# Shorter chains between the stages, and identity products in three norms, in a four-layer graph network on eight cores

## The chip, the cores and the metric

The kernel runs on one Trainium2 chip, on all eight cores at once; each core computes one batch element by itself, and the cores exchange nothing. The metric is the device time in microseconds of the slowest core. A core has TensorE (PE, products, which it writes to PSUM), VectorE (DVE), ScalarE (ACT), GpSimd (POOL) and SyncE (SP, here only the issuer of DMAs). Each engine works through its own instructions in order and waits on semaphores for the others.

## The reference

The input x is 8 x 1024 x 64, and adj is one 1024 x 1024 matrix of a sparse graph with normalized rows. Four layers follow one another, each as `x = layernorm(x + layer(x))`:

```python
# L0: Chebyshev orders of adj, K = 3, weights made per node from a 16-wide embedding
As = [I, A, 2 * (A @ A) - I]
out = einsum('bnki,nkio->bno', einsum('knm,bmc->bnkc', stack(As), x), w) + b   # w = einsum('nd,dkio->nkio', embedding, weight)
# L1: twice z = relu((A @ z) @ weights[i])
# L2: 8 attention heads of 128, then one output pass of 64
h = x @ W; s = einsum('bnd,bmd->bnm', h, h) * graph
a = softmax(where(s == 0, -1e16, s), axis=2); a @ h + b; leaky_relu
# L3: hypergraph attention with 64 hyperedges
alpha = softmax(where(H.T > 0, leaky_relu(h @ a_node, 0.2), -1e9)); agg = alpha @ h
all_he = elu(beta * h[:, None] + (1 - beta) * agg[:, :, None])    # 64 hyperedges x 1024 nodes x 64
g = einsum('bne,benf->bnf', coefs1, all_he)                       # and a gated mix of g with a diffusion
```

The layer norm subtracts the mean over the 64 features and divides by the root of the variance plus 1e-5. Everything is in fp32.

## The kernel before

The 1024 nodes are eight chunks of 128 rows (NC = 8). x lives in one SBUF tile `xn` of 128 x 8 x 64, which each stage reads and writes. Four PSUM tiles of 128 x 1024 are shared by all stages: `wide[0]`, `wide[1]`, `pair` and `spare`. The stages are written one after the other as blocks. A block holds one list of instructions per engine; at its end all engines meet before the next block starts. Within a block the order on each engine is the order in which the code is written, and semaphores tie the engines together; there is no planner.

*Node weight convolution* (`node_weight_convolution`, block of lines 83 to 191). SP issues all loads in one queue: x, the transposed adj in eight chunks, the weights, the embedding `emb`, then the constants of all later stages and the rows of adj. TensorE diffuses x (line 46, `diffuse`, 32 products of 512 columns in pairs on column halves of the array), turns the result, and gets it back as `cheb1` from two half copies of ScalarE (line 162) and VectorE (line 175). It then waits for the weights and the embedding, multiplies order 0 with the weights (line 116, `times_weights`), diffuses `cheb1` into the second product (line 46), and goes on with order 1 and order 2; order 2 waits for VectorE's `cheb2T` (line 177). For each pair j of chunks there are 24 such products into two PSUM tiles y. VectorE multiplies each 128 x 1024 tile with the embedding (line 186) and sums over its 16 entries (line 188), chunk by chunk, and adds the sums to x (line 191).

*Norm* (`layer_norm`, lines 309 to 358, called four times with the tags _0 to _3). On VectorE: sum, subtract the mean (semaphore `centred`), sum of squares after ScalarE's Square (`step` 2), the variance, ScalarE's Sqrt, reciprocal, one Newton step, product with x. ScalarE loads its Sqrt table at the start. In norm 0 TensorE also computes the Gram matrices of the heads (line 289), in norm 2 it spreads the reciprocal degrees (line 301), and ScalarE reads these (lines 294 and 306) at its end.

*Relu diffusion* (`relu_diffusion`): twice a diffusion of 32 products, a copy, and a product with a 64 x 64 weight.

*After norm 1 and after norm 2* a block of its own (`retire_semaphores`, line 1212) clears and frees the semaphores in use on GpSimd.

*Attention input* (`turn_input`, lines 708 to 736, a block of its own): ScalarE loads the Exp table, TensorE turns x into `wide[0]` (line 730), ScalarE copies it to `xt_halves` (line 718), TensorE doubles it onto all partitions by products with `fold_twice` (line 734), ScalarE and VectorE copy the halves of `xt` (lines 720 and 725).

*Attention* (`attention_pass`, once for the eight heads and once for the output): the block of the heads begins with the first keys (line 501, a product of the Gram matrix with `xt_halves`), a copy (line 585), and the scores of four chunks (line 426). Then 64 steps of turned probabilities (438), values (451) and scores on TensorE; scaling with adj (613), filling (620) and subtracting the maximum (625) on VectorE; Exp (546) and copies (557) on ScalarE.

*Hypergraph attention* (`hypergraph_attention`): a front of logits, alpha, aggregates and gates, then a loop over 32 pairs of hyperedges e. In it TensorE spreads rows (902), VectorE forms the gated product (1114), ScalarE makes Relu and Exp (1011, 1013), GpSimd adds the two (1059, semaphore `u_done`), VectorE multiplies with the coefficients (1168), and TensorE adds up (911). The stage ends with g (1173), a small attention between g and the diffusion (971 to 1188), and norm 3.

## Time and profile before

| | us |
|---|---|
| median of 3 runs | 529.85 (529.81 to 530.16) |
| the profiled execution | 528.38 |
| its span, slowest core (core 0) | 526.6 |
| its spans, all cores | 523.2 to 526.6 |
| mean granted clock of TensorE, all cores | 0.93 to 0.939 |
| busy in the span: PE, DVE, ACT, POOL | 439.0, 379.8, 282.3, 92.7 |

The span runs from a core's first to its last instruction; the profiled execution's own time holds a little more around it. Times in the rows are microseconds from the start of the span. PE is TensorE's products and PEld its weight loads. The granted clock is a share of 2.4 GHz, and 0.50 is the lower of its two levels. A plain fp32 product appears as two records and one transpose as one, so x16 in a row of line 289 is eight products.

### The profile page before, as it was taken

The page shows a single profiled execution, that of the slowest core. Times are in us where ns is not written, and L with a number is a line of the kernel's source. Part 1 is how long each engine was busy: PE and PEld are TensorE (multiplying, and loading weights), DVE is VectorE, ACT ScalarE, POOL GpSimd, SP SyncE. Part 2 cuts the span into 40 slices and gives each one's busy share as a digit, 9 for nine tenths or more (in the row PEclk, how much of TensorE's full clock was granted, in tenths as well). Part 3 has the DMA queues.
Part 4 walks back from the last instruction along what each step waited for, and adds up shares of the span by engine and source line. Part 5 has one row for each costly group of instructions (what it writes and reads, how often), then busy time and mean ns, then how long its engine had stood idle before and what let it go on. Part 6 is the DMA issues. An engine that isn't in the chain of part 4 may idle for free. (4 is left out here: it accounts for less than half of the span.)

```text
span 526.6 us, 6616 instructions; the slowest of 8 cores (523.2 to 526.6 us)
## 1 busy us (share of the span) xinstructions
PE 439.0 (83%) x2478; PEld 213.9 (41%) x2478; DVE 379.8 (72%) x510; ACT 282.3 (54%) x431; POOL 92.7 (18%) x53
## 2 busy tenths in 40 slices
PE   4589587478999999999999999967839789999981
PEld 1224233134545545454545555624623432343321
DVE  0007966289987979888888989149464799999954
ACT  1000011347776767767676777517632396989921
POOL 1000000000000000000000000000012367889940
PEclk9879979599999999999999999998977899999985
DMA  7979100140000000000000000000005000000000
GB/s 218 252 135 303 63 7 0 37 123 1 1 1 1 1 1 0 2 2 0 1 1 0 1 2 0 1 1 0 1 12 150 0 1 0 1 1 1 0 1 20
DMA packets 13615, 17.70 MB, mean 34 GB/s; under 512 B 8960, under 2 KB 10240, under 8 KB 13456
## 3 DMA queue, kind: packets, MB, share of 16 engines
q1 hardware_dynamic: 13584, 17.28, 12.1%
q8 instruction: 20, 0.33, 0.3%
q14 instruction: 11, 0.09, 0.1%
HBM read 17.02 MB, written 0.26 MB: 33 GB/s over the span
## 5 line engine op out<-in xcount | busy, mean ns | idle before, releaser
L613 DVE TENSOR_TENSOR l_scaled_scores<-wide,adj_rows 128x1024 f32<-128x1024 f32 x72 | 88.0, 1222 | 20.5 <-PE wide L426 19.9
L546 ACT ACTIVATE l_probs<-l_probs,l_neg_max 128x1024 f32<-128x1024 f32 x72 | 82.8, 1150 | 33.4 <-DVE l_neg_max L625 33.4
L557 ACT ACTIVATE l_probs_t<-pair 128x512 f32<-128x512 f32 x144 | 77.8, 592 | 31.6 <-PE pair L438 31.4
L438 PE MATMUL pair<-ident,l_probs 128*128 128x128 f32 x576 | 78.9, 280 | 15.8 <-ACT l_probs_t L557 7.2
L625 DVE CUSTOM_DVE_ANT_0 l_probs<-l_scaled_scores,l_probs 128x1024 f32<-128x1024 f32 x72 | 87.7, 1218 | 0.1
L438 PEld LDWEIGHTS pair<-ident,l_probs 128*128 128x128 f32 x576 | 62.1, 141 | 55.6 <-ACT l_probs L546 30.4
L426 PE MATMUL wide<-l_keys,l_xt 64*128 64x512 f32 x256 | 73.2, 652 | 0.7 <-ACT l_keys L585 0.7
L451 PE MATMUL spare<-l_probs_t,xn 128*64 128x256 f32 x480 | 65.0, 392 | 0.0
L620 DVE TENSOR_SCALAR l_probs<-l_scaled_scores 128x1024 f32<-128x1024 f32 x72 | 53.1, 738 | 7.7 <-PE pair L438 7.6
L451 PEld LDWEIGHTS spare<-l_probs_t,xn 128*64 128x64 f32 x480 | 29.1, 136 | 47.6 <-issue 33.7
L1114 DVE SCALAR_TENSOR_TENSOR adj_rows<-l_hT,l_agg_e,wide 128x1024 f32<-128x1024 f32 x32 | 40.8, 1278 | 2.4 <-PE wide L902 1.7
L1011 ACT ACTIVATE adj_rows<-adj_rows,l_nagg_e 128x1024 f32<-128x1024 f32 x32 | 36.7, 1146 | 8.2 <-DVE adj_rows L1114 7.8
L705 POOL TENSOR_TENSOR l_h2t<-l_h2t,l_mix_part 128x512 f32<-128x512 f32 x6 | 7.6, 1270 | 165.5 <-ACT l_mix_part L581 165.5
L330 ACT ACT_TABLE_LOAD x4 | 5.1, 1283 | 53.3 <-PEq L83 40.1
L1059 POOL TENSOR_TENSOR adj_rows<-adj_rows,l_leaky 128x1024 f32<-128x1024 f32 x11 | 26.8, 2432 | 9.2 <-ACT l_leaky L1013 8.0
L1059 POOL TENSOR_TENSOR adj_rows<-adj_rows,l_masked 128x1024 f32<-128x1024 f32 x11 | 26.2, 2386 | 6.7 <-ACT l_masked L1013 5.2
L426 PEld LDWEIGHTS wide<-l_keys,l_xt 64*128 64x128 f32 x256 | 19.9, 189 | 17.7 <-issue 14.9
L902 PE MATMUL wide<-l_beta_s,l_pick 128*128 128x512 f32 x64 | 23.5, 455 | 3.2 <-DVE adj_rows L1114 2.7
L902 PE MATMUL wide<-l_c_s,l_pick 128*128 128x512 f32 x64 | 23.2, 443 | 2.9 <-DVE l_beta_tanh L1168 1.3
L1059 POOL TENSOR_TENSOR adj_rows<-adj_rows,l_alphaT 128x1024 f32<-128x1024 f32 x10 | 23.9, 2390 | 4.1 <-DVE l_beta_tanh L1168 1.4
L902 PEld LDWEIGHTS wide<-l_beta_s,l_pick 128*128 128x128 f32 x64 | 10.2, 196 | 27.3 <-DVE adj_rows L1114 22.1
L1168 DVE TENSOR_TENSOR l_weighted<-adj_rows,wide 128x1024 f32<-128x1024 f32 x16 | 19.5, 1217 | 2.4 <-POOL adj_rows L1059 1.1
(261 smaller groups left out, 534.1 us busy)
## 6 DMA issues: line engine op xcount, KB each, us to landing
adjT<-in_adjT SPq DMA_DIRECT2D x8, 512.0 KB, 10.0
adj_rows<-in_adj SPq DMA_DIRECT2D x8, 512.0 KB, 9.7
adjT_early<-in_adjT SPq DMA_DIRECT2D x1, 2048.0 KB, 9.8
l_adjT_late<-in_adjT SPq DMA_DIRECT2D x1, 2048.0 KB, 9.8
l_w_raw<-in_weight SPq DMA_DIRECT2D x2, 768.0 KB, 18.4
l_whT<-in_WhT SPq DMA_DIRECT2D x2, 256.0 KB, 20.0
l_wh<-in_Wh SPq DMA_DIRECT2D x2, 256.0 KB, 4.7
l_maskT<-in_HT SPq DMA_DIRECT2D x2, 256.0 KB, 3.9
```

The lines of the kernel that those rows point to most:

```text
L426: last = nc.tensor.matmul(half_of(k.wide[q % 2], h), a.xt[tile_of(h), c % 2, (c // 2) * P:(c // 2 + 1) * P], keys(i)[tile_of(h), :], start ...
L438: last = nc.tensor.transpose(k.pair[:, mc * P:(mc + 1) * P], a.probs[q % 3][:, mc * P:(mc + 1) * P], k.ident[:, :])
L451: last = nc.tensor.matmul(ctx_bank(n)[tile_of(t), g * 2 * P:(g + 1) * 2 * P], values(block), a.probs_t[g][:, block, t * 2 * P:(t + 1) * 2 ...
L546: nc.scalar.activation(a.probs[q % 3][:, :], a.probs[q % 3][:, :], ACT.Exp, bias=a.neg_max[:, col:col + 1], scale=-1.0, accum_out=a.sums[: ...
L557: nc.scalar.activation(a.probs_t[n % 2][:, h * G:(h + 1) * G, turned_columns(c)], turned_block[:, h * G:(h + 1) * G, :], ACT.Copy).then_in ...
L613: nc.vector.tensor_tensor(by_parity(a.scaled_scores[q % 2][:, :]), by_parity(k.wide[q % 2][:, :]), adj_by_parity(q % NC), ALU.mult).then_i ...
L620: nc.vector.tensor_scalar(a.probs[q % 3][:, :], a.scaled_scores[q % 2][:, :], 0.0, MASKED, ALU.is_equal, ALU.mult).then_inc(filled, 1)
L625: nc.vector.tensor_tensor_reduce(out=a.probs[q % 3][:, :], in0=a.scaled_scores[q % 2][:, :], in1=a.probs[q % 3][:, :], scale=-1.0, scalar= ...
L902: last = nc.tensor.matmul(half(rows_of[kind, e], h), both, half(src, h), start=True, stop=True)
L1011: nc.scalar.activation(r_t[e % 3], w_t[e % 3], ACT.Relu, bias=nagg_e[:, e:e + 1], scale=-1.0).then_inc(r_done, 1)
L1059: nc.gpsimd.tensor_tensor(u_t[e % 2], r_t[e % 3], e_t[e % 3], ALU.add).then_inc(u_done, 1)
L1114: nc.vector.scalar_tensor_tensor(out=w_t[e % 3], in0=hT[:, :], scalar=agg_e[:, e:e + 1], in1=rows_of["beta", e][:, :], op0=ALU.subtract, o ...
```

## The change

Six things are changed.

1. In the node weight convolution TensorE does the second diffusion ahead of the weights of order 0, directly behind the two half copies. The weights of orders 0 and 1 follow together.
2. For the last pair of chunks (j = 3) TensorE does all three orders for one column half and then for the other, with a semaphore after each; VectorE multiplies and sums in halves of 512 elements, so that two pairs of instructions of 1024 become four pairs of 512.
3. `layer_norm` gets `busy`: so many products of the identity with itself into `wide[0]`, the first number at the start (behind the products of the norm, where it has any), the second behind `centred`, the third behind `step` 2. Norm 0 has (0, 0, 4), norm 1 (5, 4, 4), norm 2 (1, 4, 4), norm 3 none.
4. The semaphores used so far are cleared on GpSimd inside norms 1 and 2; the two blocks for it are gone. In these two norms ScalarE loads the Exp table behind its Sqrt; in norm 2 that is ahead of the copy of the degrees. The load of Exp at the start of the hypergraph stage is gone.
5. `turn_input` and its block are gone. The block of the heads begins with the four transposes of x, now laid over both banks of `wide[0]`; ScalarE and VectorE copy a half each; TensorE doubles the chunks of even number onto both partition halves by products with the identity (eight products of 64 x 128), computes the first keys, and doubles the chunks of odd number. The scores wait for the copies of `xt`, one by ScalarE and one by VectorE.
6. In the loop over hyperedges VectorE adds the last pair's sum (e = 31) itself, ahead of its product for e = 30; GpSimd does the 31 before.

```diff
+def keep_busy(nc, k, count):
+    for _ in range(count):
+        nc.tensor.matmul(k.wide[0][:, 0:P], k.ident[:, :], k.ident[:, :], start=True, stop=True)
...
-                def times_weights(j, orders):
+                def times_weights(j, orders, parts=range(CH)):
                     for i in orders:
-                        for col in range(CH):
+                        for col in parts:
...
                 last.then_inc(cheb1_turned, 1)
+                pe.wait_ge(cheb1_act, 1)
+                pe.wait_ge(cheb1_dve, 1)
+                diffuse(nc, k, cheb1, prod[1], range(NC)).then_inc(prod_ready, 1)
                 pe.wait_ge(w_loaded, 16 * 3)
                 pe.wait_ge(xT_act, 1)
                 pe.wait_ge(xT_dve, 1)
                 pe.wait_ge(bias_added, 1)
-                times_weights(0, (0,))
-                pe.wait_ge(cheb1_act, 1)
-                pe.wait_ge(cheb1_dve, 1)
-                diffuse(nc, k, cheb1, prod[1], range(NC)).then_inc(prod_ready, 1)
-                times_weights(0, (1,))
+                times_weights(0, (0, 1))
                 pe.wait_ge(cheb2T_ready, 1)
                 times_weights(0, (2,)).then_inc(y_ready, 1)
-                for j in range(1, G):
+                for j in range(1, G - 1):
...
+                pe.wait_ge(y_read, 2 * (G - 2))
+                for col in range(CH):
+                    times_weights(G - 1, range(K), (col,)).then_inc(y_ready, 1)
...
-                for c in range(NC):
+                for c in range(NC - 2):
...
+                for n in range(2 * CH):
+                    col, t = divmod(n, 2)
+                    c, own = NC - 2 + t, slice(col * O // CH, (col + 1) * O // CH)
+                    emb_b = emb_sb[:, c, :].unsqueeze(1).broadcast_to([P, O // CH, D])
+                    if t == 0:
+                        dve.wait_ge(y_ready, G + col)
+                    dve.wait_ge(summed_ready, NC - 3 + n)
+                    nc.vector.tensor_tensor(weighted[t][:, own, :], y[(G - 1) % 2][t][:, col * 512:(col + 1) * 512].rearrange("p (o d) -> p o d", d=D), emb_b, ALU.mult).then_inc(y_read, 1)
+                    dve.wait_ge(y_read, NC - 1 + n)
+                    nc.vector.reduce_sum(summed[:, c, own], weighted[t][:, own, :], axis=AX_X).then_inc(summed_ready, 1)
...
-def layer_norm(nc, k, tag, products=None, read_products=None):
+def layer_norm(nc, k, tag, products=None, read_products=None, retired=(), then_exp=False, busy=(0, 0, 0)):
...
+            @block.tensor
+            def _(pe):
+                if products is not None:
                     products(nc, k, pe).then_inc(in_psum, 1)
+                keep_busy(nc, k, busy[0])
+                if busy[1]:
+                    pe.wait_ge(centred, 1)
+                    keep_busy(nc, k, busy[1])
+                if busy[2]:
+                    pe.wait_ge(step, 2)
+                    keep_busy(nc, k, busy[2])
...
                 nc.scalar.activation(std[:, :], var[:, :], ACT.Sqrt).then_inc(std_ready, 1)
+                if then_exp:
+                    nc.scalar.preload_act_table(ACT.Exp)
                 if products is not None:
...
+            if retired:
+                @block.gpsimd
+                def _(pool):
+                    nc.clear_and_free_semaphores(retired)
...
+            def double_input(t):
+
+                for c in range(t, NC, 2):
+                    for half in range(2):
+                        last = nc.tensor.matmul(k.wide[1][tile_of(half), t * H2 + c // 2 * P:t * H2 + (c // 2 + 1) * P], k.xn[:, c, 0, :], k.ident[:, :], start=True, stop=True)
+                last.then_inc(input_doubled, 1)
+
             if not out:
+                for j in range(G):
+                    last = nc.tensor.transpose(k.wide[0][:, j // 2 * H2 + j % 2 * P:j // 2 * H2 + (j % 2 + 1) * P], k.xn[:, 2 * j:2 * j + 2, 0, :].rearrange("p c f -> p (c f)"), k.ident[:, :])
+                last.then_inc(input_turned, 1)
+                double_input(0)
+                pe.wait_ge(halves_act, 1)
+                pe.wait_ge(halves_dve, 1)
                 nc.tensor.matmul(k.bank_m, a.gram[:, 0, :], a.xt_halves[:, :], start=True, stop=True).then_inc(first_keys, 1)
+                double_input(1)
+                pe.wait_ge(xt_act, 1)
             for q in range(4):
+                if q == 1 and not out:
+                    pe.wait_ge(xt_dve, 1)
                 scores(q)
...
             if not out:
+                act.wait_ge(input_turned, 1)
+                nc.scalar.activation(a.xt_halves[:, 0:H2 // 2], k.wide[0][:, 0:H2 // 2], ACT.Copy).then_inc(halves_act, 1)
+                act.wait_ge(input_doubled, 1)
+                nc.scalar.activation(a.xt[:, 0, :], k.wide[1][:, 0:H2], ACT.Copy).then_inc(xt_act, 1)
                 act.wait_ge(first_keys, 1)
...
+            if not out:
+                dve.wait_ge(input_turned, 1)
+                nc.vector.tensor_copy(a.xt_halves[:, H2 // 2:H2], k.wide[0][:, H2:H2 + H2 // 2]).then_inc(halves_dve, 1)
+                dve.wait_ge(input_doubled, 2)
+                nc.vector.tensor_copy(a.xt[:, 1, :], k.wide[1][:, H2:N]).then_inc(xt_dve, 1)
             scaled_scores(0)
...
-        turn_input(nc, k, a)
...
-                nc.scalar.preload_act_table(ACT.Exp)
                 act.wait_ge(turned, 1)
...
-                for e in range(EP):
+                for e in range(EP - 1):
                     pool.wait_ge(e_done, e + 1)
...
-                    dve.wait_ge(u_done, e + 1)
+                    if e == EP - 2:
+                        dve.wait_ge(e_done, EP)
+                        dve.wait_ge(p_done, EP - 2)
+                        nc.vector.tensor_tensor(u_t[(EP - 1) % 2], r_t[(EP - 1) % 3], e_t[(EP - 1) % 3], ALU.add).then_inc(last_u_done, 1)
+                    if e == EP - 1:
+                        dve.wait_ge(last_u_done, 1)
+                    else:
+                        dve.wait_ge(u_done, e + 1)
...
-            layer_norm(nc, k, "_0", head_grams, upper_grams)
+            layer_norm(nc, k, "_0", head_grams, upper_grams, busy=(0, 0, 4))
             relu_diffusion(nc, k, net_params)
-        layer_norm(nc, k, "_1")
-        retire_semaphores()
+        layer_norm(nc, k, "_1", retired=retired_semaphores(), then_exp=True, busy=(5, 4, 4))
...
-        layer_norm(nc, k, "_2", spread_degrees, copy_degrees)
-        retire_semaphores()
+        layer_norm(nc, k, "_2", spread_degrees, copy_degrees, retired=retired_semaphores(), then_exp=True, busy=(1, 4, 4))
```

## Rows read from the trace of the kernel before

**Rows 1.** The head of the page: spans of the cores.
```profile
span 526.6 us, 6616 instructions; the slowest of 8 cores (523.2 to 526.6 us)
```

**Rows 2.** Stretches, core 0: length, busy (records) by engine, clock, DMA share, GB/s.
```profile
113.00:325.00 212.00, 203.21 (x1337) 108.14 (x1337) 186.13 (x257) 151.94 (x266) 6.96 (x6) 1.00 0.00 1
426.00:504.00 78.00, 73.53 (x266) 26.53 (x268) 72.83 (x64) 66.01 (x62) 69.25 (x30) 1.00 0.00 1
```

**Rows 3.** Timeline, first weights: start, duration, engine, line, tiles, count, idle before.
```profile
23.86 0.43 DVE L175 COPY l_cheb<-pair 128x256 f32<-128x256 f32 x1 [8.35 <-PE pair L137]
28.21 3.79 PE L116 MATMUL wide<-l_w_raw,l_cheb0T 64*128 64x512 f32 x8 [4.39 <-DMA l_emb<-in_emb]
41.12 1.88 PE L116 MATMUL wide<-l_w_raw,l_cheb2T 64*128 64x512 f32 x8
```

**Rows 4.** Timeline, the last sums of the node weight convolution.
```profile
58.51 1.23 DVE L186 TENSOR_TENSOR l_weighted<-pair,l_emb 128x1024 f32<-128x1024 f32 x1 [0.28 <-PE spare L116]
59.77 1.22 DVE L188 TENSOR_REDUCE l_summed<-l_weighted 128x64 f32<-128x1024 f32 x1
60.90 1.22 DVE L186 TENSOR_TENSOR l_weighted<-spare,l_emb 128x1024 f32<-128x1024 f32 x1
63.41 0.69 DVE L191 TENSOR_TENSOR xn<-l_x_biased,l_summed 128x512 f32<-128x512 f32 x1
```

**Rows 5.** Timeline, norm 0 and the start of the stage behind it.
```profile
64.42 3.75 PE L289 MATMUL pair<-l_whT 128*128 128x128 f32 x16 [5.96 <-PEq L83]
68.53 0.69 DVE L358 TENSOR_TENSOR xn<-xn,ln_rstd 128x512 f32<-128x512 f32 x1
69.54 9.11 PE L46 MATMUL wide<-adjT,xn 128*64 128x512 f32 x32 [1.37 <-PEq L322]
```

**Rows 6.** Stretches of core 0, columns as in rows 2.
```profile
28.20:31.90 3.70, 3.69 (x8) 1.19 (x8) 0.00 (x0) 0.00 (x0) 0.00 (x0) 0.50 0.93 207
69.50:73.30 3.80, 3.76 (x10) 1.41 (x12) 3.59 (x7) 0.00 (x0) 0.29 (x1) 0.50 0.11 24
91.20:97.10 5.90, 0.00 (x0) 0.00 (x0) 3.63 (x9) 2.12 (x3) 0.00 (x0) 0.50 0.00 0
97.10:102.20 5.10, 3.16 (x8) 1.24 (x9) 0.69 (x1) 2.48 (x3) 0.00 (x0) 0.50 0.00 0
```

**Rows 7.** A stretch of core 1: length, PE busy, clock, DMA share, GB/s.
```profile
69.50:73.50 4.00, 2.46 (x13) 0.94 0.06 14
```

**Rows 8.** Timeline, from norm 1 to the first scores.
```profile
94.27 0.21 ACT L334 ACTIVATE ln_std<-ln_var 128x8 f32<-128x8 f32 x1 [0.96 <-DVE ln_var L347]
95.35 0.69 DVE L358 TENSOR_TENSOR xn<-xn,ln_rstd 128x512 f32<-128x512 f32 x1
97.13 1.28 ACT L716 ACT_TABLE_LOAD   x1 [2.65 <-PEq L1212]
98.43 0.60 ACT L718 ACTIVATE l_xt_halves<-wide 128x512 f32<-128x512 f32 x1
104.94 3.38 PE L426 MATMUL wide<-l_keys,l_xt 64*128 64x512 f32 x8 [0.69 <-ACT l_keys L585]
107.07 1.23 DVE L613 TENSOR_TENSOR l_scaled_scores<-wide,adj_rows 128x1024 f32<-128x1024 f32 x1 [5.17 <-PE wide L426]
```

**Rows 9.** Timeline, norm 2 and the front of the hypergraph stage.
```profile
395.13 2.08 PE L846 MATMUL spare<-l_xt,l_w_raw 64*128 64x512 f32 x4 [1.02 <-DVE l_xt L1067]
403.09 1.09 PE L864 MATMUL wide<-ident,l_alpha 128*128 128x128 f32 x8
405.06 1.09 PE L871 MATMUL wide<-l_alphaT,xn 128*64 128x128 f32 x16 [0.65 <-DVE l_alphaT L1081]
```

**Rows 10.** Timeline, the last products of the loop and the tail.
```profile
506.87 1.22 DVE L1168 TENSOR_TENSOR l_weighted<-adj_rows,wide 128x1024 f32<-128x1024 f32 x1 [1.10 <-POOL adj_rows L1059]
514.17 1.85 PE L980 MATMUL spare<-l_cols,l_alpha 128*128 128x1 f32 x8
```

**Rows 11.** The same end of the tail on core 2.
```profile
511.62 1.03 PE L980 MATMUL spare<-l_cols,l_alpha 128*128 128x1 f32 x8
```

44 lines of the change are left out of this document (8 added, 36 removed).

## The prediction

> **What bounds the kernel now.** I read the spans of the eight cores first: 523.2 to 526.6 us, so the last core sets the time but none is far off [rows 1]. The profiled execution took 528.38 us around a span of 526.6, 1.5 us under the median of 529.85; I take differences from its trace and subtract them from the median. The chain of waits is no help, since it reaches back only to the last norm. Busy time by stretches says more. In the attention heads TensorE is busy for 203 of 212 us at full granted clock, and in the hyperedge loop TensorE and VectorE for 73 of 78 each [rows 2]. The change leaves the inside of both loops alone, but for the last sum, so whatever is won before them moves them as a block. The seams are different: there one engine works, the rest wait, and TensorE's granted clock is at 0.50, the lower of its two levels (1.2 GHz) [rows 6]. So I read the timeline across each seam and ask which wait ends last.
>
> **Diffusion ahead of the weights.** Both halves of cheb1 are out of PSUM at 24.29 (23.86 + 0.43). TensorE then idles until 28.21, because it waits for the embedding's DMA before the order-0 weights, and the second diffusion, which needs none of that, is queued behind them, from 31.93 on [rows 3]. Moved ahead it starts at 24.33: 3.9 us of work less on the far side of the wait. The weights come after it, long landed. Its 32 products took 7.5 us where they stood (31.93 to 39.38), so it ends after 31.8 and 28.21 is covered, and VectorE's cheb2 (0.69) hides behind orders 0 and 1 (two times 1.9 at full clock). What it can lose: the first 8 products took 3.69 at half clock [rows 6], 8 later ones 1.88 [rows 3], and the slow stretch may be a little longer from the new start. On the other side, a core whose clock is still at its upper level at 24.3 has no gap left in which it could fall. Between -4.4 and -2.5; I take **-3.6**.
>
> **Last sums in column halves.** Two multiply and reduce pairs of 1024 become four of 512, on VectorE, which is on the path here. An instruction on 1024 elements takes 1.22 and one on 512 takes 0.69 [rows 4, 5], so each of the four that are split grows by 2 x 0.69 - 1.22 = 0.16, 0.64 in all. By starts: a step that needs the one before starts 0.04 after its end, one that doesn't 0.09 ahead of it [rows 4]. That makes 4 x 0.73 + 3 x 0.60 + 0.73 = 5.45 from the first product to the final addition, against 4.90 (58.51 to 63.41). In return VectorE need not wait for the last columns of TensorE at 58.5: it follows its own sum from about 58.13. So 63.58 instead of 63.41: **+0.2**, between -0.3 and +0.7.
>
> **Norm 0, four identity products.** They stand behind the eight head products, which end at 68.17. A plain 128x128 product on 128 columns took 3.75 / 8 = 0.47 at half clock [rows 5]; at full clock I take half of it. So TensorE ends between 69.1 and 70.05, against VectorE's 69.22: the block ends 0 to 0.8 later, say 0.5. What it buys: TensorE is without a gap from 64.42 on, where it idled from 68.17 to 69.54. The diffusion behind it ran 3.8 us at 0.50 on core 0 [rows 6], so up to 1.9 us comes back. On core 1 the clock was already 0.94 there [rows 7]: nothing to win. **-1.2** for core 0, between -1.9 and +0.8.
>
> **Norm 1, semaphores, attention input.** Four edits with one answer, from the norm's end at 96.04 (95.35 + 0.69) to the first scores at 104.94 [rows 8]. (a) The block that frees semaphores goes: 97.13 - 96.04 = 1.09 stood where the boundary behind norm 0 takes 0.3 (69.22 to the first product at 69.54 [rows 5]), so -0.8; POOL is idle in the norm and hides it. (b) The Exp table load (1.28) runs behind the Sqrt, 94.48 to 95.76, under VectorE's tail. (c) Transposes, copy, doubling by fold_twice, two copies, a block boundary and the keys product become transposes, four doubling pairs beside the two half copies (0.42), the keys product, and the other pairs beside the keys' copy (0.60). At full clock TensorE needs 0.6 + 1.0 + 1.1 + 1.0 = 3.7, from half the 1.09 of the transposes, the eight products of 1.09 [rows 9] and half of the 2.04 of the keys product; no copy is late. At half clock it is about 7.3, against 7.8 before. (d) The scores in front of the first VectorE product took 2.1 and take 1.2. With (a), the first product starts at 96.37 + 4.9 = 101.3 instead of 107.07: -5.8 warm. All cold it is only -1.3, and the thirteen identity products (6.1 at 0.47, from 91.2) then run to 97.3, 1.3 past the norm: 0 in all. Do they hold the clock? Core 0 was at 0.50 all the way from 91.2 to 102.2 and beyond, with nothing on TensorE in the norm [rows 6]; now it works 60% of the norm if fast and all of it if slow, and after some microseconds of work without a gap the clock rose each time (behind the slow stretches of rows 6 at 28.2 and 69.5). I expect most cores fast and the unlucky ones to lose up to 2 us. **-5.0**, between -5.8 and 0.
>
> **Norm 2 and the front of the hyperedge stage.** The load of Exp now stands ahead of the degrees' copy on ScalarE: 390.41 + 1.28 + 0.58 = 392.3 against VectorE's 391.97, +0.3. The identity products behind the degrees' eight run to 391.8 if the clock rises on the way and to 393.3 if it doesn't: I take 392.6. The freed block gives -0.8. The stage opens at 392.8, about as before (392.99). Its gain is the clock, at 0.50 until past 400. VectorE's mask (1.27) keeps the feature copy until 394.8, so the transposes win nothing; the two logit products take 1.05 instead of 2.08 [rows 9], and VectorE's and ScalarE's chain behind them moves 1.2. On TensorE the features, the gates and two message chunks then no longer stand in front of the transposes of alpha, which started at 403.09 though alpha was ready at 402.28; now 401.1 [rows 9]. **-2.0**, between -2.5 and +0.5 (cold: 1.3 past the norm, 0.8 back).
>
> A rule speaks against the hidden loads. The load of Exp ahead of the attention ran 1.28, from 97.13 to 98.41, and the next activation started at 98.43 [rows 8]. The Trainium skill (ScalarE: Activation LUTs, What ACT_TABLE_LOAD costs) puts a drain of about 1.38 us on top of a load; by that, an estimate, the copy in norm 2 would end near 393.7. The trace shows no such time behind the load.
>
> **Last sum on VectorE.** POOL's last two sums run 502.14 to 506.84, and VectorE waits 1.26 for the one and 1.10 for the other [rows 10]. The last exponential ends at 503.15; VectorE is free at 503.29, adds in 1.22 to 504.55, when POOL's other sum ends too (504.51); the last products follow at 504.6 and 505.7. So 506.9 instead of 508.09; TensorE's sums follow. **-1.1**, between -1.2 and 0.
>
> **Tail.** TensorE stood idle 1.24 us before its last sum and 0.79 after it, and then core 0's clock fell: the tail from g to the last kappa product took 6.06, where core 2 at 0.99 took 3.98; its last four products ran 1.03 instead of 1.85 [rows 10, 11]. The first gap, 506.91 to 508.15, shrinks to 0.1. Core 0 can win 2.1, a typical core half: **-1.0**, between -2.1 and 0.
>
> **Sum.** -3.6 + 0.2 - 1.2 - 5.0 - 2.0 - 1.1 - 1.0 = -13.7. The slowest core will be one that fared worse with the clock than core 0 does in this sum (+0.3): -13.4. Span 513.2, median 529.85 - 13.4 = **516.4 us**.
>
> **Rivals.**
> 1. *The clock falls between norm and next stage on the slowest core.* For: the gaps after the last identity products, about 1.5 us. Input stage -2.5 instead of -5.0, norm 2 -1.2, norm 0 -0.6, tail -0.6: 3.7 less, 520.1.
> 2. *Identity products do not lift it at all* and only lengthen the norms: -3.6 + 0.2 + 0.8 + 0 + 0.5 - 1.1 + 0 = -3.2, 526.6. Against: ordinary products lifted it, on core 1 even those of norm 0 [rows 7].
> 3. *A load holds ScalarE for a second 1.28.* Norm 1 ends at 97.05 (+1.0), norm 2's copy at 393.6 (+1.3 beyond mine): 518.7. The Trainium skill (ScalarE: Activation LUTs, What ACT_TABLE_LOAD costs) would have it so.
> 4. *Slower:* the heads' loop, entered otherwise, spends a stretch at 1.2 GHz. TensorE is its bound (203 of 212 us), so a slow us costs half of one; it decides from 27 us on, and 32 us would give 532.4. Against: 1.00 over all 212 us.
> 5. *The change does not shorten what it says*, each wait moving to a DMA: the time stays at 529.9. The one transfer on the path lands by 28.2, under the diffusion, so hardly.
>
> **Chances.** Forecast 0.66; rival 1 0.20; rival 2 0.06; rival 3 0.03; rival 4 0.03; rival 5 0.02. The forecast's own spread is 514 to 518.5. The 8-in-10 range takes in rival 1: 513.6 to 521.0. About 0.2% (1.1 us) is what a measurement can tell: faster 0.95, same 0.02, slower 0.03.
>
> **What would show it.** Second diffusion from about 24.3; first scaled scores near 107.07 - 9.6 = 97.5; granted clock near 1.00 in the input stage and from the logits on; the block of norm 0 ended by TensorE, not VectorE; in the loop of the heads the same length; the last two VectorE products without a wait for POOL. Wrong would be: 0.50 at the input stage on most cores, or norms longer than 1 us more.

## The result, and the profile after

The changed kernel takes **521.53 us** (median of 4 runs, 520.43 to 522.27), the kernel before 530.0 beside it (529.81 to 530.22). The ratio is 0.9838, 95% interval 0.9816 to 0.9860: 8.5 us faster, where the prediction had 13.4. The time lies 0.5 us above the upper end of the range. The profiled execution took 520.86 us around a span of 518.9. In some executions the cores of one die show a lower granted clock and need some per cent longer; every time, mean and ratio here leaves these out.

The head of the page, and the spans of the cores, each with its mean granted TensorE clock:

```profile
span 518.9 us, 6753 instructions; the slowest of 8 cores (506.8 to 518.9 us)
...
core 0: 515.5 us, clock 0.961
core 1: 514.8 us, clock 0.961
core 2: 506.8 us, clock 0.974
core 3: 511.8 us, clock 0.968
core 4: 512.2 us, clock 0.969
core 5: 512.6 us, clock 0.965
core 6: 511.2 us, clock 0.968
core 7: 518.9 us, clock 0.953
```

This answers to [rows 1], and most of what was missed is in it. Before, the eight cores lay within 3.4 us of one another; now they lie 12.1 apart, nearly in the order of their clocks. Over the timed runs the mean core went from 525.9 us (21 runs of the kernel before, beside the first experiments) to 513.25 (-12.6, close to the forecast), but the slowest of the eight, which sets the time, from 2.6 us above that mean to 6.2 above it.

The table is worked out from the starts and ends of the same instructions in the two profiled executions, on all eight cores: forecast, mean over the cores, and the slowest core of after (core 7) against the slowest of before (core 0). A minus is time won.

| stretch | forecast | mean core | slowest core |
|---|---|---|---|
| start to the end of the last sums | -3.4 | -4.9 | -2.8 |
| norm 0 and relu diffusion | -1.2 | +0.1 | +0.4 |
| norm 1 to the first scaled scores | -5.0 | -5.9 | -5.9 |
| attention heads, to norm 2 | 0 | +0.3 | +3.2 |
| norm 2 to the first product of the hyperedge loop | -2.0 | -1.4 | -0.4 |
| the loop | -1.1 | +0.4 | -0.2 |
| tail with norm 3 | -1.0 | -1.0 | -2.1 |
| sum | -13.7 | -12.3 | -7.7 |

**First stage.** Timeline: start, duration, engine, line, tiles, count, idle before; the copy that ends cheb1 and the second diffusion on core 0, then the second diffusion on core 2 and on core 7:

```profile
24.67 0.43 DVE L184 COPY l_cheb<-pair 128x256 f32<-128x256 f32 x1 [9.58 <-PE pair L144]
25.25 8.58 PE L53 MATMUL spare<-adjT,l_cheb 128*64 128x512 f32 x32 [0.61 <-DVE l_cheb L184]
...
22.43 7.09 PE L53 MATMUL spare<-adjT,l_cheb 128*64 128x512 f32 x32 [0.61 <-DVE l_cheb L184]
...
25.40 9.38 PE L53 MATMUL spare<-adjT,l_cheb 128*64 128x512 f32 x32 [0.61 <-DVE l_cheb L184]
```

The diffusion starts right behind cheb1 and no longer stands behind the embedding, as in [rows 3] it did. But the same 32 products take 7.09, 8.58 or 9.38 us, by the clock, and start at other times: over the eight cores cheb1 is ready at 22.3 to 27.6 us. Before it was ready at 24.3 to 26.2 (in e4 below, with the same first stage, at 22.0 to 26.1), and every core then waited for the embedding, until 27.4 to 29.6. At the end of the last sums the cores before were 3.6 us apart and at norm 1 only 1.5; now they are 6.5 and 7.6.

**Clock, stretch by stretch.** Length, busy (records) of PE, PEld, DVE, ACT, POOL, then granted clock, DMA share, GB/s. Core 0:

```profile
66.40:76.10 9.70, 8.31 (x50) 3.76 (x52) 7.28 (x11) 0.98 (x2) 0.24 (x1) 1.00 0.04 9
76.10:79.50 3.40, 3.40 (x10) 1.19 (x10) 3.40 (x4) 0.00 (x0) 0.00 (x0) 0.50 0.00 0
...
87.80:92.60 4.80, 3.61 (x26) 3.04 (x26) 3.57 (x9) 3.31 (x4) 0.00 (x0) 1.00 0.00 0
92.80:97.70 4.90, 4.84 (x44) 3.03 (x46) 1.12 (x2) 1.58 (x3) 0.00 (x0) 1.00 0.46 156
377.80:382.60 4.80, 4.79 (x29) 4.47 (x30) 3.62 (x9) 3.61 (x5) 0.00 (x0) 0.50 0.00 0
383.30:392.10 8.80, 6.08 (x28) 2.12 (x27) 6.15 (x10) 2.65 (x4) 4.38 (x4) 1.00 0.58 176
458.40:461.80 3.40, 3.40 (x8) 1.17 (x4) 1.75 (x2) 1.40 (x2) 2.55 (x2) 0.50 0.00 0
```

Norm 1 and the attention input run at 1.00 (2.4 GHz) where [rows 6] had 0.50 (1.2 GHz); so does the front of the hyperedge stage. The first two rows show norm 0's identity products buying the clock for the first relu diffusion, and its loss again behind that: from 76.10 the second one runs at 0.50.

**Norm 1 to the scores, and norm 2's load.** Timeline of core 0:

```profile
91.00 1.28 ACT L362 ACT_TABLE_LOAD   x1
91.85 0.69 DVE L391 TENSOR_TENSOR xn<-xn,ln_rstd 128x512 f32<-128x512 f32 x1
92.86 0.63 PE L544 MATMUL wide<-ident,xn 128*128 128x128 f32 x4 [1.12 <-PEq L341]
96.53 1.99 PE L461 MATMUL wide<-l_keys,l_xt 64*128 64x512 f32 x8
97.70 1.23 DVE L669 TENSOR_TENSOR l_scaled_scores<-wide,adj_rows 128x1024 f32<-128x1024 f32 x1 [0.37 <-PE wide L461]
...
381.06 1.28 ACT L362 ACT_TABLE_LOAD   x1
382.36 0.60 ACT L325 ACTIVATE rdeg_halves<-pair 128x512 f32<-128x512 f32 x1
```

From the norm's end (92.54) to the first scaled scores it is 5.16 us, where [rows 8] had 11.03. In norm 2 the copy starts 0.02 behind the load, at 382.36.

**The end of the heads' loop on core 7**, timeline and then two stretches (columns as above):

```profile
334.70 1.13 PE L506 MATMUL pair<-l_ctx,l_wh 64*128 64x512 f32 x4 [0.79 <-DVE l_ctx L698]
337.14 1.90 PE L526 MATMUL spare<-l_leaky,l_wo 128*64 128x512 f32 x4 [1.31 <-ACT l_leaky L614]
339.91 2.08 PE L586 MATMUL wide<-l_xt_halves,l_fold_twice 64*128 64x512 f32 x4 [0.87 <-DVE l_xt_halves L753]
343.97 4.58 PE L461 MATMUL wide<-l_xt_halves,l_xt 64*128 64x512 f32 x12 [0.94 <-PEq L442]
346.08 1.23 DVE L669 TENSOR_TENSOR l_scaled_scores<-wide,adj_rows 128x1024 f32<-128x1024 f32 x1 [3.37 <-PE wide L461]
...
330.10:337.30 7.20, 5.10 (x76) 4.06 (x74) 0.69 (x1) 1.71 (x2) 0.00 (x0) 1.00 0.01 2
337.30:347.50 10.20, 8.39 (x20) 2.71 (x19) 2.76 (x4) 1.19 (x2) 0.00 (x0) 0.50 0.00 0
```

Here is the +3.2 of the table. Behind a stretch with gaps of 0.79 and 1.31 us the clock falls, and the whole chain from the head's output to the output head's first scores is walked at 1.2 GHz: products of 1.90 and 2.08. The other seven cores walk it at full clock (280.1 us from the first scores to norm 2, core 7 283.3), and so did all eight before (280.1 to 280.3).

**In the hyperedge loop** the clock falls on six of the eight cores (before: two), each time behind the one-column products of L971. Core 0:

```profile
455.86 1.84 PE L971 MATMUL spare<-l_cols,l_ind_tanh 128*128 128x1 f32 x16
...
458.20 1.85 PE L941 MATMUL pair<-l_beta_tanh,fold 128*64 128x512 f32 x4
```

That fall is the last of the stretches above (458.40 to 461.80). Cores with the dip spend 84.0 to 84.2 us in the loop, the two without it 83.0 and 82.9; the slowest core is one of these two.

**The loop's end**, core 0:

```profile
493.24 1.06 ACT L1042 ACTIVATE l_masked<-adj_rows 128x1024 f32<-128x1024 f32 x1
493.30 2.38 POOL L1088 TENSOR_TENSOR adj_rows<-adj_rows,l_leaky 128x1024 f32<-128x1024 f32 x1
494.55 2.21 DVE L1196 TENSOR_TENSOR adj_rows<-adj_rows,l_masked 128x1024 f32<-128x1024 f32 x1
496.68 1.21 DVE L1204 TENSOR_TENSOR l_beta_tanh<-adj_rows,wide 128x1024 f32<-128x1024 f32 x1
497.81 1.21 DVE L1204 TENSOR_TENSOR l_weighted<-adj_rows,wide 128x1024 f32<-128x1024 f32 x1
```

Neither product waits for POOL any more (1.10 in [rows 10]), but the sum that VectorE took over needs 2.21 us, not the 1.22 of the forecast. From the last exponential's end to the last product's end it is 4.72 us; before it was 4.94.

### The profile page after: what moved, and what is told of

Its sections match the earlier page's. It is cut to its first block and busy times, and to the rows that moved or that the text cites. A ratio compares the mean times of both kernels' runs of the same rounds, so it can differ in the third digit from the quotient of the medians.

```text
span 518.9 us, 6753 instructions; the slowest of 8 cores (506.8 to 518.9 us)
## 1 busy us (share of the span) xinstructions
PE 444.0 (86%) x2558; PEld 221.2 (43%) x2558; DVE 382.5 (74%) x516; ACT 282.3 (54%) x431; POOL 90.4 (17%) x52
## 5 line engine op out<-in xcount | busy, mean ns | idle before, releaser
L598 ACT ACTIVATE l_probs<-l_probs,l_neg_max 128x1024 f32<-128x1024 f32 x72 | 82.8, 1150 | 34.8 <-DVE l_neg_max L681 34.8
L461 PE MATMUL wide<-l_keys,l_xt 64*128 64x512 f32 x256 | 72.0, 640 | 0.2 <-DVE l_scaled_scores L669 0.2
L1143 DVE SCALAR_TENSOR_TENSOR adj_rows<-l_hT,l_agg_e,wide 128x1024 f32<-128x1024 f32 x32 | 40.8, 1277 | 2.5 <-PE wide L932 1.7
L1040 ACT ACTIVATE adj_rows<-adj_rows,l_nagg_e 128x1024 f32<-128x1024 f32 x32 | 36.7, 1146 | 8.2 <-DVE adj_rows L1143 7.6
L1088 POOL TENSOR_TENSOR adj_rows<-adj_rows,l_masked 128x1024 f32<-128x1024 f32 x10 | 23.9, 2390 | 5.7 <-ACT l_masked L1042 4.2
## 6 DMA issues: line engine op xcount, KB each, us to landing
adjT<-in_adjT SPq DMA_DIRECT2D x8, 512.0 KB, 9.7
adj_rows<-in_adj SPq DMA_DIRECT2D x8, 512.0 KB, 10.4
l_whT<-in_WhT SPq DMA_DIRECT2D x2, 256.0 KB, 20.1
```

Of the source, the lines that this page charges most:

```text
L461: last = nc.tensor.matmul(half_of(k.wide[q % 2], h), a.xt[tile_of(h), c % 2, (c // 2) * P:(c // 2 + 1) * P], keys(i)[tile_of(h), :], start ...
L598: nc.scalar.activation(a.probs[q % 3][:, :], a.probs[q % 3][:, :], ACT.Exp, bias=a.neg_max[:, col:col + 1], scale=-1.0, accum_out=a.sums[: ...
L1040: nc.scalar.activation(r_t[e % 3], w_t[e % 3], ACT.Relu, bias=nagg_e[:, e:e + 1], scale=-1.0).then_inc(r_done, 1)
L1088: nc.gpsimd.tensor_tensor(u_t[e % 2], r_t[e % 3], e_t[e % 3], ALU.add).then_inc(u_done, 1)
L1143: nc.vector.scalar_tensor_tensor(out=w_t[e % 3], in0=hT[:, :], scalar=agg_e[:, e:e + 1], in1=rows_of["beta", e][:, :], op0=ALU.subtract, o ...
```

## The experiments

Times are medians, and means over the cores and of the slowest core are taken over the timed runs, 4 to 10 for each changed kernel unless said otherwise. Counts of cores and stretches come from one profiled execution of each. Beside each batch the kernel before stood at 525.5 to 525.9 for the mean core and 528.0 to 528.5 for the slowest.

### The change taken apart

**e1_diffuse_only.** The kernel before, with the diffusion moved alone:

```
                 last.then_inc(cheb1_turned, 1)
+                pe.wait_ge(cheb1_act, 1)
+                pe.wait_ge(cheb1_dve, 1)
+                diffuse(nc, k, cheb1, prod[1], range(NC)).then_inc(prod_ready, 1)
                 pe.wait_ge(w_loaded, 16 * 3)
...
-                times_weights(0, (0,))
-                pe.wait_ge(cheb1_act, 1)
-                pe.wait_ge(cheb1_dve, 1)
-                diffuse(nc, k, cheb1, prod[1], range(NC)).then_inc(prod_ready, 1)
-                times_weights(0, (1,))
+                times_weights(0, (0, 1))
```

> The kernel before with one edit: the second diffusion ahead of the order-0 weights. Theory A (the chain is cut as predicted): every core ends its node weight convolution about 4 us earlier, counted from cheb1, and the time is near 530.0 - 4 = 526. Theory B (the wait for the embedding used to hide how late the transposed adj arrives on a core, and now that shows on the slowest core): the median core gains 4, the slowest only 1 to 3, so 527 to 529, with the spans of the eight cores further apart than the 3.4 us of before.

Measured: 526.66 us, ratio 0.9918 (0.9891 to 0.9945). The mean core went from 525.9 to 520.1 (-5.7), the slowest from 528.5 to 524.1 (-4.4). In its profile the stretch from cheb1 to the weights of order 2 is 11.8 us on the mean core, where it was 16.1. So one single edit, without an identity product anywhere, already spreads the cores: the slowest stands 4.0 above the mean, where it stood 2.6, and three cores lose the clock at the end of the heads (281.5 to 283.1 us).

**e4_identity_only.** The kernel before with the identity products in its three norms:

```
-        layer_norm(nc, k, "_1")
+        layer_norm(nc, k, "_1", busy=(5, 4, 4))
```

> The kernel before with the identity products alone (the same numbers in norms 0, 1 and 2; semaphore blocks, table loads and attention input as before). Theory A (the clock is held through the norms, even across the separate block): the input stage, at full clock, is shorter by about 3 us (7.8 to 4.8), the hyperedge front by 1 to 1.5; norms 0 and 2 longer by 0.5 each: 526. Theory B (the longer gap of the separate block lets the clock fall again on most cores): 528 to 530.5.

Measured: 527.72 us, 0.9951 (0.9928 to 0.9974), between the two theories; mean core -2.5, slowest -2.6. The clock rises in the norms, but the seam behind norm 1 keeps its gaps (1.93, 1.28, 1.05 us on core 0) and the stretch from norm 1 to the scores goes only from 15.8 to 14.9 or 15.0 us on four cores and not at all on the other four. From norm 2 to the first product of the hyperedge loop the mean core wins 2.0 us (35.6 against 37.6).

**e2_no_identity.** The changed kernel without them (all three `busy=` taken out):

> The changed kernel without any identity product in the norms. Theory A (they hold TensorE's clock at the attention input and the front of the hyperedge stage): the clock is at 0.50 in both again, the input stage costs 3 to 4 us more, the front 1 to 1.5, and norm 0 ends 0.5 earlier: 521.5 + 4 = 525.5. Theory B (the shorter chains gave everything, the identity products only lengthen blocks): 521.5 or a little less.

Measured: 522.93 us, 0.985 (0.9799 to 0.990); mean core 515.4 against 513.25 with them, slowest 520.5 against 519.4. Norm 1 to the first scores takes 12.04 us on the mean core, not 9.96, by products like this one of core 1, at twice the 1.12 of core 0 in the changed kernel:

```profile
97.07 2.03 PE L549 MATMUL spare<-l_xt_halves,l_gram 128*128 128x512 f32 x2
```

So of the -5.9 of that seam, 3.8 are the shorter chain by itself and 2.1 the identity products. The two need each other: alone the products gave that stretch 0.4 us on the mean core. Five cores now also lose 1.4 us at the end of the heads (281.5 instead of 280.1). From norm 2 to the loop the mean core takes 36.1 us without the identity products and 36.2 with them: there the shorter chain gave all that the change won. But the loop takes 85.7 us instead of 83.9, as five cores lose the clock once more near its start.

**e3_norm0_plain.** Only the four of norm 0 taken out:

> The changed kernel without the four identity products of norm 0 (norms 1 and 2 keep theirs). Theory A (they end the block 0.5 us later and what the earlier rise gives is lost again when the clock falls in the gap behind the first relu diffusion): within 0.7 us of 521.5, the stretch from the first relu diffusion to norm 1 at 21.3 to 21.8 on most cores, as in the changed kernel. Theory B (the prediction's): 1.2 us slower, 522.7.

Measured: 520.51 us, 0.9806 (0.9762 to 0.9850); mean core 514.5 (+1.3), slowest 518.1 (-1.3). Two measurements of the changed kernel itself differ by 1.2 on the mean core (e10 below), so this tells little of the time. The stretch that the four products are for tells more: from the last sums to norm 1 the mean core takes 26.1 us without them, and 26.6 and 26.0 with them in two profiles. They buy nothing there. In its profile seven of the eight cores fall at the end of the heads, where one of eight did in the profile of the changed kernel. Why is not shown by these runs.

### Where the spread of the cores comes from

**e10_changed_again.** The changed kernel, unaltered, beside the three that follow.

> The changed kernel once more, for the spread of its cores over more executions. All theories: mean over the cores near 513.3, the slowest core 5 to 7 us above that mean (before: 2.6 above), time near 521.5.

Measured: 519.51 us (6 runs), 0.9795 (0.9765 to 0.9825). Mean core 512.0, slowest 517.0. In its profile two cores have the dip at the end of the heads, with 283.3 and 283.4 us. The slowest stands 5.0 above the mean. The same program thus gave 521.5 and 519.5, so a difference of 2 us between two of the kernels here shows nothing by itself.

**e11_gated.** The second diffusion held back until the weights and the embedding are there:

```
                 last.then_inc(cheb1_turned, 1)
+                pe.wait_ge(w_loaded, 16 * 3)
                 pe.wait_ge(cheb1_act, 1)
                 pe.wait_ge(cheb1_dve, 1)
                 diffuse(nc, k, cheb1, prod[1], range(NC)).then_inc(prod_ready, 1)
-                pe.wait_ge(w_loaded, 16 * 3)
```

> The changed kernel, but the second diffusion also waits for the weights and the embedding, so that all cores start it after that DMA, as the order-0 weights did before. Theory A (the wait hid how late the adj chunks arrive and put every core's clock in the same state; without it the cores drift apart): the cores' spans draw together again to a standard deviation near 1.7 to 2.2 (changed: 3.9), the mean rises by about 4 to 517, and the time only by 0 to 2, to 521.5 to 523.5. Theory B (the spread arises later, from the identity products and the clock in the attention and hyperedge stages): the deviation stays near 3.5 and the time rises by the full 4, to 525.5.

Measured: 523.45, 0.9879 (0.9857 to 0.9902). Mean core 519.1, slowest 521.5: against the repetition of the changed kernel the mean core loses 7.1 us, the slowest 4.5, and the slowest stands 2.4 above the mean instead of 5.0. The deviation is 1.8, as theory A has it, but the price is not: the time rises by 3.9 over the repetition, the mean by 7.1, and of this the stretch from cheb1 to order 2 holds 5.8 in the profiles. So the common wait for one transfer, the wait that the change removes, does hold the cores together. The kernels below that fill gaps show that it is not the only thing that does.

**e12_arrival_only.** The changed kernel with identity products in the first stage alone, behind every chunk and in both gaps around the transposes of cheb1:

```
                     last = diffuse(nc, k, xn, prod[0], range(c, c + 1))
+                    keep_busy(nc, k, 3 if c < NC - 1 else 2, k.pair[:, 0:P])
...
                 last.then_inc(cheb1_turned, 1)
+                keep_busy(nc, k, 2, k.spare[:, 512:512 + P])
```

> The changed kernel with three identity products on TensorE behind each adj chunk of the first diffusion, and two each in the two gaps around the transposes of cheb1. Theory A (the clock at the start of the second diffusion is half of what sets the cores apart): the stretch from cheb1 to order 2 is 7.2 us on all cores instead of 7.2 to 9.5, the mean falls by 1 to 1.5, the deviation to about 3, and the time by 1 to 2.5, to 519 to 520.5. Theory B (only the arrival of adj matters): cores and time as in the changed kernel, or 0.5 slower by the added products.

Measured: 523.17, 0.9876 (0.9855 to 0.9898); mean core 517.2, slowest 4.2 above it. That is slower than either theory. The diffusion runs at full clock on all eight cores (7.2 us), as meant, but cheb1 is ready only at 27.1 to 30.1 us instead of 22.3 to 27.6. Core 1, a stretch and the last chunk's products:

```profile
13.00:26.00 13.00, 13.00 (x76) 7.51 (x76) 0.69 (x1) 0.00 (x0) 0.00 (x0) 1.00 1.04 256
...
25.70 1.08 PE L53 MATMUL spare<-adjT,xn 128*64 128x512 f32 x4
```

TensorE is busy for 13.00 of 13.00 us: with three products behind each chunk it, and no longer the DMA, sets when the last chunk is through (25.70 here, 20.65 on this core in the changed kernel). A filler is free only while what it delays has room.

**e9_fill_arrival.** The same, and identity products in the gaps of the relu diffusion and at the end of the heads:

```
                     diffuse(nc, k, x if l == 0 else z, k.wide[0][:, l * 512:(l + 1) * 512], range(NC)).then_inc(prod_ready, 1)
+                    keep_busy(nc, k, 3, k.spare[:, 0:P])
...
                     last.then_inc(mixed, 1)
+                    keep_busy(nc, k, 3 - l, k.spare[:, 0:P])
...
                 elif kind == "mix":
+                    if i == NI - 1:
+                        keep_busy(nc, k, 5, k.wide[0][:, 0:P])
...
+                    if step == ST and not out:
+                        pe.wait_ge(scaled, ST)
+                        keep_busy(nc, k, 3, k.wide[0][:, 0:P])
...
             pe.wait_ge(scaled, ST)
+            keep_busy(nc, k, 3, k.wide[0][:, 0:P])
```

> As the one before, and identity products also in the gaps of the two relu diffusions (3, 3, 3, 2) and at the end of the attention heads (3, 5, 3), where an unlucky core's clock fell. Theory A: the stretch from the first relu diffusion to norm 1 is 19.7 us on nearly all cores (now 19.7 to 21.4) and from the heads' end to the output pass 4.7 (now up to 7.0): mean near 510.5, time 515 to 517.5. Theory B (each added product costs its own length where a gap is shorter than thought, and the clock falls elsewhere instead): 519 or more.

Measured: 518.50, 0.9783 (0.9762 to 0.9803). Every core takes 19.9 us for the relu stage and 280.0 from the first scores to norm 2, as theory A has it. Mean core 513.5, slowest 516.4: 2.9 above it. The mean is 3 us worse than theory A, since the products behind each chunk cost that in the first stage, as in e12.

**e8_fill_all.** The same without anything added in the first stage:

> The changed kernel with identity products in the gaps of the three relu diffusions (3 before each wait, then 3, 2, 1 behind each) and in the gaps at the end of the heads' loop (3, 5 and 3), nothing added in the arrival stage. Theory A, the spread between cores is made by clocks that fall in gaps: the relu stage takes 19.9 and the heads' end 4.6 on all cores, but the first stage stays uneven (22.3 to 27.6 us to the first half of cheb1, diffusion 7.2 to 9.5), so the mean over the cores is about 510 and the slowest 514 to 515, median 515 to 517. Theory B, the spread comes from the arrival of the inputs and moves through the rest unchanged: mean 511 to 512, slowest 6 above it, median 518 to 520.

Measured: 516.34, 0.9734 (0.9698 to 0.9769). Mean core 510.6, slowest 514.05, 3.5 above it: theory A. (The stage has two relu diffusions, not three, so the numbers behind them are 3 and 2.)

**e13_fill_light.** And with just two products behind the last chunk and two behind the transposes of cheb1:

> The same with 2 identity products behind the last product of the first diffusion and 2 behind the transposes of cheb1, none behind the single chunks. The first diffusion's own course is untouched, so cheb1 is ready at most 0.5 us later than in the kernel without them, where the products behind each chunk cost about 4. Theory A: the second diffusion runs at full clock on more cores (7.2 on at least 6) and the slowest core gains about 1 us over the kernel without them. Theory B: the clock at that point depends on the single chunks' gaps before, so nothing changes, within 0.5 us of that kernel.

Measured: **514.95, 0.9713 (0.9687 to 0.9739)**, the fastest of all; mean core 510.2, slowest 512.6, 2.4 above it as in the kernel before. In its profile cheb1 is ready at 22.8 to 25.7 us, so these four delay nothing that shows, and the diffusion takes 7.2 on all eight cores. Three stretches of core 7 (diffusion; relu stage; end of the heads), all at full clock:

```profile
23.00:33.00 10.00, 9.78 (x50) 4.39 (x48) 0.62 (x2) 0.98 (x2) 0.00 (x0) 1.00 0.85 142
64.80:84.70 19.90, 19.41 (x119) 9.54 (x119) 13.78 (x20) 1.64 (x4) 0.25 (x1) 1.00 0.02 5
327.00:340.00 13.00, 11.60 (x98) 7.29 (x96) 3.45 (x5) 2.89 (x4) 0.00 (x0) 1.00 0.01 1
```

Against e8 the mean core gains only 0.4 us and the slowest 1.4; the intervals of the two overlap.

Taken together, the profiles say this of the first stage. With the wait for the embedding ahead of the diffusion or of the weights (before, e4, e11), the cores end the last sums 3.3 to 4.0 us apart. Without the wait and without a filler ahead of the second diffusion (nine profiles) it is 4.5 to 10.2. Without the wait but with such fillers (e12, e9, e13) it is 2.8 to 3.7, no more than cheb1 itself is apart there. So a clock held at 1.00 keeps the cores as close as the wait did, without its price.

### Single terms of the sum

**e5_pool_last_sum.** The last sum of the loop back on GpSimd:

```
-                for e in range(EP - 1):
+                for e in range(EP):
                     pool.wait_ge(e_done, e + 1)
```

> The changed kernel with the last sum of the hyperedge loop back on GpSimd. If the prediction's reading of that wait holds, VectorE waits 1.1 us for GpSimd ahead of its last product again, and the last products of TensorE follow 1.1 us later on every core (stretch from the degrees' sum to the last product 92.1 on a core without a clock dip, instead of 91.0). Rival: GpSimd, entered earlier, is no longer late and the stretch stays at 91.0.

Core 0, the last exponential and the last product:

```profile
485.95 1.06 ACT L1042 ACTIVATE l_masked<-adj_rows 128x1024 f32<-128x1024 f32 x1
...
490.74 1.22 DVE L1197 TENSOR_TENSOR l_weighted<-adj_rows,wide 128x1024 f32<-128x1024 f32 x1 [1.10 <-POOL adj_rows L1088]
```

The wait of 1.10 is back, and from 487.01 to 491.96 it is 4.95 us, against 4.72 in the changed kernel: the edit is worth 0.2 us here, not 1.1. (This kernel, e6 and e14 have one timed run each, 523.0, 520.78 and 522.52 us; they are read by their rows alone.)

**e14_two_sums.** Both of the last two sums on VectorE, none beside them on GpSimd:

```
-                for e in range(EP - 1):
+                for e in range(EP - 2):
                     pool.wait_ge(e_done, e + 1)
...
-                    if e == EP - 2:
+                    if e >= EP - 2:
```

> The changed kernel with both of the last two sums of the hyperedge loop on VectorE, so that GpSimd has nothing to do beside them. In the changed kernel the one sum there took 2.21 us while GpSimd's own sum ran beside it, where the prediction had 1.22. Theory C, VectorE's addition of two SBUF tensors stands still while GpSimd works on SBUF: both sums take 1.22 here, and from the end of the last exponential (494.30 on core 0 of the changed kernel) to the end of the last product it is 5.05 instead of 4.72 (four instructions of 1.22 behind one another, plus 0.14 of product left over). Theory D, such an addition takes 2.2 by itself, whoever works beside it: both take 2.2, and the stretch is 7.0.

Core 0, same kinds of rows:

```profile
487.99 1.06 ACT L1042 ACTIVATE l_masked<-adj_rows 128x1024 f32<-128x1024 f32 x1
...
489.29 1.22 DVE L1196 TENSOR_TENSOR adj_rows<-adj_rows,l_leaky 128x1024 f32<-128x1024 f32 x1
490.54 1.22 DVE L1203 TENSOR_TENSOR l_beta_tanh<-adj_rows,wide 128x1024 f32<-128x1024 f32 x1
491.68 1.22 DVE L1196 TENSOR_TENSOR adj_rows<-adj_rows,l_masked 128x1024 f32<-128x1024 f32 x1
492.93 1.22 DVE L1203 TENSOR_TENSOR l_weighted<-adj_rows,wide 128x1024 f32<-128x1024 f32 x1
```

Both sums take 1.22: the same instruction on the same operands takes 2.21 only while GpSimd adds beside it. The stretch is 5.10 us (489.05 to 494.15), and 4.98 on the mean core against 4.72, so the changed kernel's split is the better by 0.3. In the tail behind it four of the eight cores lose the clock (14.3 to 16.4 us to the end instead of 13.2).

**e6_whole_columns.** The last sums of the first stage in whole columns, as before (`for c in range(NC)`, the column halves taken out):

> The changed kernel with the last sums of the first stage in whole columns, as before. The prediction has the halves cost 0.2 us (0.64 more work on VectorE, 0.4 less wait for TensorE): the stretch from the first product with the weights to the end of the sums, 26.6 on all cores in the kernel before, should then be 0.2 shorter than in the changed kernel. Rival: VectorE follows TensorE to the end, and whole columns are 0.3 us or more longer.

Measured on core 0: 36.35 to 62.85 from the first product with the weights to the end of the sums, 26.50 us, against 26.63 in the changed kernel (33.76 to 60.39). The halves cost 0.13 us. (The 26.6 of the expectation is the changed kernel's; in the kernel before, the second diffusion stood within this stretch, and it was 35.2 to 36.7.)

## Why the prediction was right, and where it failed

**The slowest core (+0.3): this step failed, and it is the miss.** The prediction summed what core 0 of the trace would win, -13.7, and allowed 0.3 for "the slowest core". The mean core won 12.6 us, and 13.7 in the repetition (525.7 to 512.0). In the same two measurements the slowest core moved away from the mean by 3.5 and 2.4 us more than before. With -12.6 and +3.5 one is at -9.1 (the medians differ by 8.5). The error was of kind, not of size alone: the eight cores share the program, not the course of their clocks, and the time is the largest of eight draws.

Two things make the draws differ more. First, the wait for the embedding went. It stood in [rows 3] as 4.39 us of idle time, read there as a cost to be removed; it also hid how unevenly cheb1 was ready and at what clock the diffusion behind it ran. Put it back (e11) and the slowest is within 2.4 us of the mean again, at a price of 7.1 on the mean core; hold the clock there and in the later gaps instead (e13) and it is 2.4 as well, with a mean core 1.8 us faster than in the repetition. Second, no later stage makes up for it, and one adds to it. The relu stage takes 19.7 us or 21.3 to 21.8 by the clock, before as after. Before, the two cores with the longest first stage happened to have the short relu stage, and 3.6 us between the cores became 1.5; in the profile after, 6.5 became 7.6. The end of the heads took 280.1 to 280.3 on all cores before and 283.3 on the slowest after. Fill these gaps (e8, e9, e13), and all 24 cores of the three profiles take 19.9 to 20.1 and 280.0: that the gaps cost the clock is shown. That the moment at which a core arrives decides which gap it is, is only argued. The dips of the hyperedge loop (+1.1 on six cores) miss the slowest and add nothing.

**How near the mean is, is in part luck.** By stages the forecast missed by up to 1.5 us in both directions: the first stage and the attention input gave more than the sum had (-4.9 and -5.9 for -3.4 and -5.0), norm 0 and the loop cost where they should have given (+0.1 and +0.4 for -1.2 and -1.1). These cancel. Core 0 itself, for which the sum was made, went from 526.6 to 515.5, -11.1. The repetition's 519.5 us lies inside the range and the first measurement's 521.5 outside it; both lie 3 us or more above the forecast of 516.4.

**Heads' loop (0): failed on the core that counts.** The prediction took over the 1.00 of the middle of the loop [rows 2] and gave rival 4 a price of half a microsecond for each slow one over 27 us or more. The place of danger was not in the loop but at its end, outside the window that was read: 10.2 us at 0.50, for 3.2. In eight profiles of kernels that have the changed input stage, norm 1's and norm 2's identity products, and no filler in the heads (after, e10, e5, e6, e14, e3, e11, e12), one to seven cores have it, the slowest core of the execution in six of the eight. e1, without any identity product, has it on three cores; the kernel before and e4 have it on none.

**Diffusion (-3.6): mechanism right, size off.** From cheb1 to order 2 the mean core won 4.5 us, and 4.4 in e1, at the end of the range of 2.5 to 4.4; core 0 won 4.6. What the sum left out is that TensorE, no longer idle ahead of the weights, is at 0.50 for less time. Core 0 before, and then after:

```profile
22.50:32.70 10.20, 5.60 (x14) 2.20 (x16) 0.43 (x1) 0.54 (x2) 0.00 (x0) 0.50 1.02 182
...
21.50:28.30 6.80, 5.50 (x16) 1.85 (x14) 0.43 (x1) 0.98 (x2) 0.00 (x0) 0.50 0.94 173
```

The prediction feared a longer slow stretch; it became 3.4 us shorter, and on three of the eight cores the whole diffusion runs at full clock (7.2 us from cheb1 to its end). Between cheb1 and order 2 the mean core spends 6.4 to 6.8 us at 0.50 in the three profiles with the wait (before, e4, e11), and 0.6 to 2.2 in three without it (after, e10, e1). The rest of the 5.7 that e1 won over the timed runs is not placed. In the table's -4.9, 0.5 us is cheb1 itself, which was ready earlier in that profile; no edit explains it.

**Last sums (+0.2):** 0.13 (e6).

**Norm 0 (-1.2): failed.** The cost came as forecast (+0.4, TensorE ends the block), the clock rose as forecast, and then the stage gave only 0.3 on the mean core, since it fell again behind the first relu diffusion (76.10 on core 0). That second gap was priced nowhere; the "up to 1.9 us comes back" held only for a clock that stays. Without the four products the two together are no longer (e3).

**Norm 1, semaphores, input (-5.0): right, a little low.** -5.9 on every core, so the warm end of the range (-5.8) and not the mixture with unlucky cores. e2 and e4 show the parts: 3.8 by the shorter chain, 2.1 by the identity products in it.

**Norm 2 and front (-2.0): a little high.** -1.4 on the mean core, -0.8 on core 0. The logit products do run at about 1.13 us instead of 2.08. "Granted clock near 1.00 from the logits on" failed on five cores: theirs falls once more ahead of the loop, as on all eight before, and they take 36.9 to 37.4 us from norm 2 to the loop where the other three take 34.8.

**Last sum on VectorE (-1.1): failed, on every core.** The edit gave 0.2 on the stretch itself (e5). The forecast took 1.22 for the addition from rows in which one operand lies in PSUM. Here both lie in SBUF, and GpSimd's own sum runs beside it to 495.68. The Trainium skill (SBUF — State Buffer, Who interferes with whom) says that a VectorE instruction with two SBUF inputs contends with a GpSimd instruction that reads SBUF, and that the one that starts later is blocked until the other ends. The traces agree: 2.21 us beside GpSimd, 1.22 without it (e14). By that rule, an estimate, it should end at 495.68 + 1.22 = 496.90; it ended at 496.76. A row of the kernel before had it already, VectorE's addition of two SBUF tensors within the loop, 1277 ns beside a sum of GpSimd, where 512 elements otherwise took 0.69 us:

```profile
L1155 DVE TENSOR_TENSOR l_coef<-xn,l_ind_rows 128x512 f32<-128x512 f32 x1 | 1.3, 1277 | 0.0
```

**Tail (-1.0): right.** -1.0 on the mean core, -2.1 on the slowest, as forecast for "typical" and for core 0. The gap ahead of TensorE's last sum shrank from 1.24 to 0.06 us as forecast, though it only moved: 1.33 us now stand ahead of the sum before it. The place counts. In the ten profiles with the gap so moved no core of 80 loses the clock in the tail (13.2 to 13.4 us from VectorE's last product to the end); in the five with it ahead of the last sum (before, e1, e4, e5, e14) 15 cores of 40 do, with 14.3 us or more. Why just one core does in e5 and six did before stays open.

**The rivals.** Rival 1, the clock falls between a norm and the next stage on the slowest core, gave 520.1, nearest to the result. Its terms add up to 4.3 less and not 3.7, which makes 520.7. That it comes near is luck: behind norm 1, where it had its largest term, the clock falls on no core, and its places are others. Rival 2 is refuted by e2 (norm 1 to the scores 12.0 us without the products, 10.0 with them), rival 5 by the first stage. Rival 3, a second hold of ScalarE by the table load, is refuted by norm 2: load until 382.34, next activation at 382.36. The Trainium skill (ScalarE: Activation LUTs, What ACT_TABLE_LOAD costs) sets a drain of about 1.38 us on top; no run here shows one.

## What to carry to other kernels

In a program on several cores, ask of every wait that goes whether it held the cores together, and read the spans and the seams of all cores: a saving counts by what the last core gets of it. Where such a wait goes, hold TensorE's clock in its place (e13). A filler product belongs into each gap in which a clock can fall, the ones far behind the change too, and is free only where its engine isn't what the next step waits for (e12 against e13). Before an operation moves to VectorE, look where its operands lie and what GpSimd does beside it.

## What the runs showed of the hardware, unexpected

- Eight cores with one program lose the clock in different gaps: in one execution the same stretch took 280.1 or 283.3 us, another 19.7 or 21.4, another 83.0 or 84.2. A few identity products in the gaps of the first two made them the same on 24 of 24 cores.
- The one-column products of L971 are followed by a fall to 1.2 GHz, on six of eight cores, although TensorE's records leave no gap there (455.86 to 460 on core 0).
- An addition of 1024 elements with both operands in SBUF took 2.21 us beside GpSimd's own of 2.38; a product with one operand in PSUM took 1.22 beside the same.
